# Three edge passes of a graph network: 42, 56 and 42 of 1568 gathered columns fetched row by row by SyncE and ScalarE, the other gathers written out

**Profile.** The page is one execution under the profiler, slowest core; times in us unless marked ns, Lnnn a source line. Parts: engine busy times, 40 slices in busy tenths (PEclk is TensorE's granted clock), DMA queues, the critical chain, the costliest instruction groups (busy, mean ns, idle before and its releaser), DMA issues. The chain is left out here.

```text
span 7699.4 us, 64609 instructions
## 1 busy us (share of the span) xinstructions
PE 1239.8 (16%) x5607; PEld 1009.5 (13%) x5607; DVE 3305.2 (43%) x9829; ACT 795.3 (10%) x2386; POOL 5225.7 (68%) x5618
## 2 busy tenths in 40 slices
PE   0000730000000000410000000000033333333336
PEld 0000410000000000410000000000033333333334
DVE  9986974444444444562222222222233333333332
ACT  0001741111111111210000000000000000000001
POOL 5106547777777777627777777776577777777776
PEclk6555975555555555755555555555555555555555
DMA  1002013333333333212222222221122222222221
GB/s 47 6 22 59 0 59 127 129 127 128 128 128 129 127 129 126 86 34 52 52 53 52 52 52 53 52 52 49 40 65 66 65 65 66 65 65 65 66 65 44
DMA packets 366333, 547.51 MB, mean 71 GB/s; under 512 B 116157, under 2 KB 216637, under 8 KB 364672
## 3 DMA queue, kind: packets, MB, share of 16 engines
q1 hardware_dynamic: 198018, 361.11, 12.5%
q0 software_dynamic: 168000, 184.57, 11.3%
q10 hardware_dynamic: 288, 1.57, 0.1%
HBM read 217.13 MB, written 326.54 MB: 71 GB/s over the span
## 5 line engine op out<-in xcount | busy, mean ns | idle before, releaser
L1591 POOL DMA_INDIRECT G<-htab,win x1568 | 1495.5, 954 | 601.8 <-issue 475.9
L1291 POOL DMA_INDIRECT G<-htab,win x1568 | 1532.0, 977 | 528.7 <-issue 347.1
L1691 POOL DMA_INDIRECT G<-htab,win x1568 | 1493.1, 952 | 478.3 <-issue 437.3
L1705 PE MATMUL bank<-We,attr 33*128 33x64 f32 x3136 | 764.3, 422 | 1382.0 <-DMA attr<-attrT 1380.6
L1705 PEld LDWEIGHTS bank<-We,attr 33*128 33x128 f32 x3136 | 696.8, 324 | 1449.5 <-issue 828.6
L1732 DVE TENSOR_TENSOR D<-G,bank 128x256 f32<-128x256 f32 x392 | 165.1, 421 | 1182.4 <-DMA G<-htab,win 1178.0
L1225 PE MATMUL bank<-ident,Wo 128*128 128x128 f32 (+1 forms) x4 | 1.4, 414 | 4112.5 <-PEq L1282 2061.3
L1601 DVE COPY win<-row_src 128x4 int32 (+1 forms) x396 | 69.2, 175 | 1277.1 <-DMA G<-htab,win 1277.1
L1324 DVE SCALAR_TENSOR_TENSOR Wo<-Wo,gate_dst,G 128x128 f32<-128x128 f32 x1568 | 546.1, 348 | 28.3 <-issue 12.3
L1328 DVE SCALAR_TENSOR_TENSOR Wo<-Wo,gate_max,G 128x128 f32<-128x128 f32 x1568 | 541.4, 345 | 0.0
L1225 PEld LDWEIGHTS bank<-ident,Wo 128*128 128x128 f32 (+1 forms) x4 | 0.5, 166 | 4113.2 <-issue 4113.2
(11 more groups left out here) (303 smaller groups left out, 2597.3 us busy)
## 6 DMA issues: line engine op xcount, KB each, us to landing
r<-Wo SPq DMA_DIRECT2D x392, 512.0 KB, 2.8
r<-Wo SPq DMA_DIRECT2D x784, 128.0 KB, 1.8
G<-htab,win POOLq DMA_INDIRECT x4704, 2.4
attr<-attrT SPq DMA_DIRECT2D x392, 64.0 KB, 1.9
htab<-HY SPq DMA_DIRECT2D x6, 1568.0 KB, 5.2
R<-r,win POOLq DMA_INDIRECT x294, 2.4
X<-x SPq DMA_DIRECT2D x1, 3136.0 KB, 10.9
out<-X SPq DMA_DIRECT2D x1, 3136.0 KB, 8.9
```

Source lines behind the costliest of these rows:

```text
L1291: pool.indirect_dma_start(G[:, g, k, F:2 * F], None, htab[0], bass.IndirectOffsetOnAxis(win[:, g, k:k + 1], 0)).then_inc(gathered[g], 16)
L1591: pool.indirect_dma_start(G[:, g, k, :], None, htab[1], bass.IndirectOffsetOnAxis(win[:, g, k:k + 1], 0)).then_inc(gathered[g], 16)
L1691: pool.indirect_dma_start(G[:, g, k, :], None, htab[2], bass.IndirectOffsetOnAxis(win[:, g, k:k + 1], 0)).then_inc(gathered[g], 16)
L1705: mm = pe.matmul(bank[b][:, k * F:k * F + F], attr[:, b, k * P:k * P + P], We[:, :], start=True, stop=True)
```

**Old kernel.**

| what | value |
|---|---|
| median of 3 runs | 7701.69 us |
| profiled execution, its own time | 7701.1 us |
| span in the profile | 7699.4 us |
| GpSimd (POOL) busy | 5225.7 us (68%) |
| VectorE (DVE) busy | 3305.2 us (43%) |
| TensorE (PE) busy | 1239.8 us (16%) |
| ScalarE (ACT) busy | 795.3 us (10%) |
| first to last start of gathers, max pass (L1291) | 1085.2 to 3093.5 us |
| the same, sum pass (L1591) | 3397.6 to 5369.6 us |
| the same, attr pass (L1691) | 5559.3 to 7528.9 us |

**Task.**

```python
# second layer (max pass): sorted by dst
m = h[src]
s, s2 = segment_sum(m, dst, N), segment_sum(m * m, dst, N)
mx, mn = segment_max(m, dst, N), segment_min(m, dst, N)
...
# third layer (sum pass): the roles of src and dst exchanged
msgs = x[src]                      # with dst, src = edge_index
out = segment_sum(msgs, dst, num_segments=x.shape[0])
...
# fourth layer (attr pass): sorted by dst
edge_embedding = edge_attr @ We.T + be
messages = relu(x[row] + edge_embedding)
aggregated = segment_sum(messages, col, num_segments=x.shape[0])
```

**Patch.** In each pass the last column of some groups is no longer gathered by GpSimd. In the max and the attr pass it is the last column of groups 8, 18 and 27 of each 28 (42 columns in all), in the sum pass that of groups 6 and 13 of each 14 (56 columns). At the start of a pass VectorE, TensorE and ScalarE turn the ids of these columns into rows, and SyncE takes them through DRAM into one partition of SBUF. SyncE and ScalarE load ids from there into registers and issue one transfer for each row: SyncE lanes 0 to 63 (max pass) or 0 to 55, ScalarE the others. The rows of a column are issued during the segment of groups before the one that uses it (the first column of a pass during its own), a multiple of four rows after each group, into the tile `GR`. GpSimd's gathers have no loop any more: each is an instruction of its own that reads its ids from the id table itself, into a ring of seven groups; the window copies are gone. The other engines' loops have 28 or 14 groups in a body. The diff, cut to its core:

```diff
-BODY = 16
 GRP = 4
-PAR = BODY // GRP
-ITERS = TILES // BODY
+GROUPS = TILES // GRP
+RING = 7
+PASSES = {"max": {"unroll": 28, "at": (8, 18, 27), "by_sp": 64},
+          "sum": {"unroll": 14, "at": (6, 13), "by_sp": 56},
+          "attr": {"unroll": 28, "at": (8, 18, 27), "by_sp": 56}}
...
+class Apart:
+    def __init__(self, name, order):
+        plan = PASSES[name]
+        self.unroll, self.at, self.by_sp = plan["unroll"], plan["at"], plan["by_sp"]
+        self.order, self.m, self.iters = order, len(plan["at"]), GROUPS // plan["unroll"]
+        self.n = self.m * self.iters
+        self.by_act = P - self.by_sp
+    def which(self, g):
+        return self.at.index(g) if g in self.at else None
+    def columns(self, g):
+        return GRP - (g in self.at)
+    def landed(self, i, g):
+        mine = [h for h in range(g % RING, self.unroll, RING)]
+        each = sum(self.columns(h) for h in mine)
+        return (i * each + sum(self.columns(h) for h in mine if h <= g)) * 16
+    def share(self, i, g, lanes):
+        j = next(k for k, last in enumerate(self.at) if last >= g)
+        first = self.at[j - 1] + 1 if j else 0
+        length = self.at[j] - first + 1
+        k, quads = g - first, lanes // 4
+        todo = []
+        if isinstance(i, int) and i == 0 and j == 0 and k < length - 3:
+            todo.append((0, 0, 4 * (k * quads // (length - 3)), 4 * ((k + 1) * quads // (length - 3))))
+        if not (isinstance(i, int) and i * self.m + j + 1 == self.n):
+            todo.append((i * self.m + j + 1, (j + 1) % self.m,
+                         4 * (k * quads // length), 4 * ((k + 1) * quads // length)))
+        return todo
+    def free(self, i, g):
+        j = next(k for k, last in enumerate(self.at) if last >= g)
+        body = i + (j + 1) // self.m - 1
+        if isinstance(body, int) and body < 0:
+            return 0
+        return body * self.unroll + self.at[(j + 1) % self.m] + 1
...
+        gathered = sems("gathered", RING)
+        side_f_in, side_turned, side_i_in, side_out, side_in = (
+            sem("side_f"), sem("side_turned"), sem("side_i"), sem("side_out"), sem("side_in"))
+        side_list = nc.dram_tensor("side_list", [3 * 56, P], I32).ap()
+        rows_sp, rows_act = sems("rows_sp", 3), sems("rows_act", 3)
+        rows_sp_2, rows_act_2 = sems("rows_sp_2", 2), sems("rows_act_2", 2)
+        edge_max, edge_sum, edge_attr = Apart("max", by_dst), Apart("sum", by_src), Apart("attr", by_dst)
...
+        def list_columns(dve, apart, side_f):
+            for j, g in enumerate(apart.at):
+                dve.tensor_copy(side_f[:, j::apart.m],
+                                apart.order["row"][:, g * GRP + GRP - 1:TILES:apart.unroll * GRP]).then_inc(side_f_in, 1)
+        def turn_list(pe, apart, side_f, turn, copies):
+            pe.wait_ge(side_f_in, copies + apart.m)
+            pe.transpose(bank[7][0:apart.n, 0:P], side_f[:, :], ident[:, :]).then_inc(side_turned, 1)
+        def list_ids(act, apart, side_i, turn):
+            act.wait_ge(side_turned, turn + 1)
+            act.activation(side_i[:, :], bank[7][0:apart.n, 0:P], ACT.Copy).then_inc(side_i_in, 1)
+        def keep_list(sp, apart, side_i, ids, turn):
+            kept = side_list[turn * 56:turn * 56 + apart.n, :]
+            sp.wait_ge(side_i_in, turn + 1)
+            sp.dma_start(kept, side_i[:, :]).then_inc(side_out, 16)
+            sp.wait_ge(side_out, turn * 16 + 16)
+            for q, (lo, hi) in enumerate(((0, apart.by_sp), (apart.by_sp, P))):
+                sp.dma_start(ids[q:q + 1, 0:apart.n * (hi - lo)].rearrange("o (n w) -> o n w", w=hi - lo),
+                             kept[:, lo:hi].unsqueeze(0)).then_inc(side_in, 16)
+        def fetch_rows(eng, regs, table, ids, q, apart, i, g, GR, cols, landed):
+            lanes, lane_0 = (apart.by_sp, 0) if q == 0 else (apart.by_act, apart.by_sp)
+            for number, j, lo, hi in apart.share(i, g, lanes):
+                if hi > lo:
+                    eng.load(regs[0:hi - lo], ids[q:q + 1, bass.ds(number * lanes + lo, hi - lo)])
+                    for e in range(lo, hi):
+                        node = eng.snap(regs[e - lo], min_val=0, max_val=NPAD - 1)
+                        eng.dma_start(GR[lane_0 + e:lane_0 + e + 1, j, cols], table[bass.ds(node, 1), :]
+                                      ).then_inc(landed[j], 16)
         def pna_edges():
...
-                        def gather(i, g):
-                            n = i * PAR + g
-                            pool.wait_ge(win_ready, n + 1)
-                            wait(pool, max_done, (n - PAR) * GRP + GRP)
-                            pool.sem_inc(pool_passed, 1)
-                            for k in range(GRP):
+                        for n in range(GROUPS):
+                            g, r = n % U, n % RING
+                            wait(pool, max_done, (n - RING) * GRP + GRP)
+                            for k in range(apart.columns(g)):
+                                t = n * GRP + k
                                 pool.indirect_dma_start(
-                                    G[:, g, k, F:2 * F], None, htab[0],
-                                    bass.IndirectOffsetOnAxis(win[:, g, k:k + 1], 0)).then_inc(gathered[g], 16)
-                        pipeline(pool, gather)
+                                    G[:, r, k, own], None, htab[0],
+                                    bass.IndirectOffsetOnAxis(by_dst["row"][:, t:t + 1], 0)).then_inc(gathered[r], 16)
+                    @block.tensor
+                    def _(pe):
+                        turn_list(pe, apart, side_f, turn, copies)
                     @block.scalar
                     def _(act):
+                        list_ids(act, apart, side_i, turn)
+                        regs = [act.alloc_register(f"max_act{j}") for j in range(16)]
+                        def square_and_negate(a, last):
+                            square = act.activation(a[..., 2 * F:3 * F], a[..., own], ACT.Square)
+                            negate = act.activation(a[..., 0:F], a[..., own], ACT.Copy, scale=-1.0)
+                            if last:
+                                square.then_inc(parts_done, 1)
+                                negate.then_inc(parts_done, 1)
                         def parts(i, g):
-                            act.wait_ge(gathered[g], i * (GRP * 16) + GRP * 16)
-                            act.activation(G[:, g, :, 2 * F:3 * F], G[:, g, :, F:2 * F], ACT.Square
-                                           ).then_inc(parts_done, 1)
-                            act.activation(G[:, g, :, 0:F], G[:, g, :, F:2 * F], ACT.Copy, scale=-1.0
-                                           ).then_inc(parts_done, 1)
-                        pipeline(act, parts)
+                            n, r, j = i * U + g, g % RING, apart.which(g)
+                            act.wait_ge(gathered[r], base[r] + apart.landed(i, g))
+                            square_and_negate(G[:, r, 0:apart.columns(g), :], last=j is None)
+                            if j is not None:
+                                act.wait_ge(rows_sp[j], i * (apart.by_sp * 16) + apart.by_sp * 16)
+                                act.wait_ge(rows_act[j], i * (apart.by_act * 16) + apart.by_act * 16)
+                                square_and_negate(GR[:, j, :], last=True)
+                            if isinstance(i, int) and i == 0 and g == 0:
+                                act.wait_ge(side_in, turn * 32 + 32)
+                            wait(act, max_done, apart.free(i, g) * GRP)
+                            act.sem_inc(act_passed, 1)
+                            fetch_rows(act, regs, htab[0], ids, 1, apart, i, g, GR, own, rows_act)
+                        pipeline(act, U, parts)
...
                         def runs(i, g):
...
+                                row = G[:, r, k, :] if k < apart.columns(g) else GR[:, j, :]
...
+                        keep_list(sp, apart, side_i, ids, turn)
+                        sp.wait_ge(side_in, turn * 32 + 32)
+                        regs = [sp.alloc_register(f"max_sp{j}") for j in range(16)]
                         def store(i, g):
-                            n, b = i * PAR + g, g % 2
+                            n, b = i * U + g, g % 2
                             sp.wait_ge(sum_done, n * GRP + GRP + 1)
                             sp.sem_inc(sp_passed, 1)
                             sp.wait_ge(max_done, n * GRP + GRP)
                             sp.sem_inc(sp_passed, 1)
                             sp.dma_start(out_v[:, bass.ds(n * GRP, GRP), :], Wo[:, b, :, :]).then_inc(sent[b], 16)
-                        pipeline(sp, store)
+                            fetch_rows(sp, regs, htab[0], ids, 0, apart, i, g, GR, own, rows_sp)
+                        pipeline(sp, U, store)
...
         def sum_edges():
...
+                    def _(act):
+                        list_ids(act, apart, side_i, turn)
```

(120 more changed lines are left out.)

113 lines of the change are left out of this document (49 added, 64 removed).

**Predicted.** GpSimd was taken to bound the three edge passes: 7702 us before, less 177 us for the gathers taken off it, plus 5 us for lists and first columns, gave 7530 us, with a range of 7500 to 7620.

**Effect.** The edit cost 6.0% of the run time.

The changed kernel took 8166.07 us (median of 4 runs, 8160.31 to 8169.33) against 7701.17 us for the kernel before in the same comparison: a ratio of 1.0603 with a 95% interval of 1.059 to 1.0616. It is 465 us slower. The forecast was 7530 us, so 636 us are to be explained.

A forecast was written before the change was run, and what follows sets the result against it.

The forecast's parts named there:

- GpSimd bounds the passes, and 140 gathers fewer are worth 177 us: GpSimd's gathers fill the three edge passes; taking off 42, 56 and 42 saves 54 + 70 + 53 = 177 us.
- Writing the gathers out leaves their gap as it is, and the ring gains next to nothing: GpSimd: the 0.30 us gap between gathers stays without the loop; the larger ring gains next to nothing.
- the range had been widened: Upper side of the range, to 7620 us, for slower gathers in written-out code or beside row transfers.
- ScalarE has 0.63, 0.49 and 0.60 us a row in the three passes: Time ScalarE has per row in max, sum and attr pass, beside its arithmetic, in groups of 5.0 to 5.1 us.
- SyncE has more: SyncE was said to have more time per row than ScalarE's 0.63, 0.49 and 0.60 us; no size given.
- The strongest way to slower: Sum pass: rows cost ScalarE over 0.49 us to issue; at 0.55 us the total is 7844 us.
- A chance of 0.11 for slower: Whole kernel: chance 0.11 of slower, against 0.86 for faster and 0.03 for within 0.2%.
- The rows' latency is hidden: Row transfers on SyncE and ScalarE, spread over seven to ten groups of the segment before: only their issue rate counts.
- 5 us for lists and first columns: The lists of ids and the first column of each pass cost 5 us in all.

**Why the prediction was wrong.**

The main cause: the rows that the change gave to SyncE made its stores of the results late, and VectorE and then GpSimd waited for them. In the max and sum passes (330 us above the forecast) SyncE hadn't the time for the rows and what comes with them; in the attr pass (273 us) it had just enough, but the rows stood between its loads and its stores. With SyncE's rows alone left out the kernel took 7745.77 us instead of 8166.07; with ScalarE's alone left out it took 8133.46. ScalarE, too, was over its time in the sum pass, which stayed as long with SyncE's rows left out.

1. **GpSimd bounds the passes, and 140 gathers fewer are worth 177 us.** Right about the kernel before, and right as a price. With 28 columns set apart in each pass the kernel took 7580.33 us, ratio 0.9842 (0.9826 to 0.9859): 84 x 1.26 = 106 us saved, and 16 us more, which is what the written-out gathers and the ring gained alone. With all 140 columns set apart and all row transfers kept, but the ids loaded only once a pass, it took 7571.65 us; that is 177 us saved and 16 gained, less 51 that the attr pass and 9 that its end kept, to within 5 us. The price holds as long as GpSimd remains the bound, which in the change it did not.

2. **Writing the gathers out leaves their gap as it is, and the ring gains next to nothing.** Right to 0.2%: alone these took 7684.78 us, ratio 0.9982 (0.9973 to 0.9992). They aren't the cause. Nor did the gathers get slower beside row transfers, for which the range had been widened: their mean length stayed 973, 955 and 955 ns.

3. **ScalarE has 0.63, 0.49 and 0.60 us a row in the three passes; "SyncE has more".** This is the step that failed. It set up a budget per row for ScalarE and didn't do the sum for SyncE, whose loop also holds the store and, in the attr pass, the load of attributes, and it left out what comes with rows but isn't a row. SyncE's slack was in the trace before: it waited for VectorE 1619, 1703 and 1438 us in the three passes, 4.1, 4.3 and 3.7 us a group. In the sum pass SyncE's group of eight rows costs 3.21 us for the rows (0.40 us each, within any of the budgets), and also 0.39 us for the store, 1.20 us from store to first row, mostly the load of ids into registers (median 0.87 us), 0.37 us of register work, and 2.7 us more at each turn of the 14-group loop, 0.19 us a group. With some slower rows (in about every fourth group the eight take 3.55 us) that is 5.41 us a group from one turn to the next, against GpSimd's 4.84, and 392 x (5.41 - 4.84) = 223 us, where the pass was measured 209 us above the forecast. ScalarE's budget was also drawn from the group's length before, 5.03 us; at the 4.84 us that the forecast itself implies it is 0.47 us a row. The max pass wasn't added up in this way, but it shows the same signs: SyncE waits 8 times in 392, its load of ids had a median of 1.45 us, and a group takes 2075.0 / 392 = 5.29 us where GpSimd needs 1954.5 / 392 = 4.99. Taking the loads of ids away, with all 17,920 transfers kept, brought the max and sum passes to 1951.7 and 1899.9 us, GpSimd's pace.

4. **The strongest way to slower: a row on ScalarE costs more than 0.49 us, and the sum pass goes by it; 7844 us.** The mechanism came true, for ScalarE as well: with SyncE's rows left out the sum pass stayed at 2109.8 us, which is 2109.8 / (392 x 10.3) = 0.52 us a row, loads and turns included. But this case covered one pass and one engine. SyncE was over its time in the max and sum passes and in the wrong order in the attr pass, and the time was 322 us beyond even this case. A chance of 0.11 for slower was low for a budget with so little room and with no line of the trace that gave the price of a row.

5. **The rows' latency is hidden, "and only the issue rate counts".** True of the rows, not of what stands behind them on the same engine. In the attr pass SyncE's own instructions need 4.8 us a group, no more than GpSimd's 4.89 (2158 us of the stretch 5820:7978 less 312 us of waits, for 382 groups). The pass lost 272.8 us, more than either of the others, since SyncE's order made a loop: load of attributes, landing, TensorE, VectorE, store, rows, next load. With these loads issued four groups ahead instead of two, and no instruction fewer, the pass fell from 2189.6 to 1916.6 us and the kernel to 7883.54. The window of two groups was enough before, when nothing stood between store and load.

6. **5 us for lists and first columns.** Not measured apart, but small: with 28 columns a pass, lists and first columns included, the kernel saved all of the 106 + 16 us but 2. Behind the last gathers of the sum and attr passes 25 and 15 us were added. They go when the engines that issue rows keep up: with the attributes loaded four groups ahead the end came 169 us after the last gather instead of 185, and with ids loaded once the attr pass began 185.2 us after the sum pass instead of 214.4. With ScalarE's rows alone it was still 214.7 us, with SyncE's alone 199.4. That this is work left in the ring of seven is a reading; no run shows it.

Not settled: why the load of ids takes a median of 1.45 us in the max pass, with eight or four ids at a time, and 0.87 in the sum pass, with eight; and what a loop turn costs apart from this kernel. Neither was tried.

**What to carry to other kernels.**

Before work is moved to an "idle" engine, add up that engine's whole instruction stream for one period, waits aside: register loads, address arithmetic, the transfers it already issues and the turn of its loop, because the busy shares leave all of these out. Two columns set apart in every 28 groups fitted into the slack and the kernel became 1.6% faster; with three (max and attr pass) and four (sum pass) it became 6% slower, and only the attr pass got back to GpSimd's pace with three, once its loads were issued further ahead. So the amount is to be raised only while the engine still waits once a period. And an engine that issues both loads and stores in a fixed order gets a latency loop when new work is put between them; loads further ahead cut it.

**What the runs showed of the hardware.**

- A row transfer of 256 bytes with its address from a register took SyncE a median of 0.228 us to issue (ScalarE 0.214), and SyncE 0.42 us from one to the next with the register instructions around it.
- Loading four or eight ids from SBUF into registers took SyncE a median of 0.81 to 1.45 us, by pass, and 0.46 us at least. In the attr pass loads of four took 0.64 us and loads of eight 0.91; in the max pass they took 0.5 to 0.7 and some 1.5 (a few loads of each read off). The Trainium skill, "DMA: Bandwidth & Descriptors", section "Latency and other measured facts", gives about 600 ns as the floor of such a load; the shortest ones here lie somewhat below it, the medians above.
- A backward branch over 14 groups of such code cost SyncE some 2.6 us, 2.5 of them between the branch and the next instruction. With such loops on SyncE and ScalarE the instruction queue moved 7.59 MB, against 0.18 MB before; with the written-out gathers and no rows it moved 1.83 MB, and there GpSimd's gaps between gathers stayed at 0.30 us.
- 17,920 transfers of 256 bytes beside the gathers left the mean length of a gather as it was: 973, 955 and 955 ns in the three passes with them, 973, 951 and 952 ns with the gathers written out and no rows.
